# A two-layer decoder on one core: attention probabilities transposed by VectorE in 32x32 blocks, performer sums with tokens on partitions

**Profiler page.** The page is one execution under the profiler, slowest core; times in us unless marked ns, Lnnn a source line. Parts: engine busy times, 40 slices in busy tenths (PEclk is TensorE's granted clock), DMA queues, the critical chain, the costliest instruction groups (busy, mean ns, idle before and its releaser), DMA issues.

```text
span 1394.7 us, 27872 instructions
## 1 busy us (share of the span) xinstructions
PE 1303.8 (93%) x10554; PEld 1014.1 (73%) x10554; DVE 737.2 (53%) x1799; ACT 746.2 (54%) x2641; POOL 450.3 (32%) x565
## 2 busy tenths in 40 slices
PE   4598999999999999999999999999999999999967
PEld 3466786867778686777868777786867778686755
DVE  3346373655647365564746556473655647364343
ACT  3446464564646556464655646465564646554242
POOL 1142333342333334233332423233242323324222
PEclk8699999999999999999999999999999999999977
DMA  8500000000000000000000000000000000000000
GB/s 291 179 5 5 5 5 1 13 1 12 2 9 5 1 13 1 12 2 9 5 2 12 1 12 2 9 5 2 12 1 8 6 9 6 5 1 5 1 5 4
DMA packets 19155, 23.92 MB, mean 17 GB/s; under 512 B 4816, under 2 KB 16848, under 8 KB 19024
## 3 DMA queue, kind: packets, MB, share of 16 engines
q1 hardware_dynamic: 19024, 22.13, 4.8%
HBM read 20.03 MB, written 2.10 MB: 16 GB/s over the span
## 4 chain that ended last, share of the span: by engine, by line
PE 84%; DVE 9%; ACT 3%; issue 1%; POOL 1%; DVEq 0%
PE ps L574 21%; PE ps L602 8%; PE ps L444 7%; PE ps L730 7%; PE ps L438 7%; PE ps L740 6%; PE ps L463 4%; PE ps L454 4%; PE ps L471 4%; PE ps L750 3%; PE ps L432 3%; PE ps L753 2%; DVE b_xT L1177 2%; PE ps L632 2%; DVE b_xT L1059 2%
## 5 line engine op out<-in xcount | busy, mean ns | idle before, releaser
L574 PE MATMUL ps<-wmoe,m_wx 128*128 128x384 f32 x1024 | 351.0, 491 | 1.2 <-issue 1.0
L574 PEld LDWEIGHTS ps<-wmoe,m_wx 128*128 128x128 f32 x1024 | 188.2, 190 | 123.5 <-issue 7.4
L826 ACT ACTIVATE a_probs<-a_probs,a_nmax 128x128 f32<-128x128 f32 x512 | 198.2, 389 | 115.2 <-DVE a_nmax L1054 113.0
L987 POOL TENSOR_TENSOR m_wx<-m_wbc,m_xT 128x512 f32<-128x512 f32 x128 | 162.4, 1269 | 216.8 <-PE ps L574 177.8
L1048 DVE TENSOR_TENSOR a_probs<-ps,mask 128x512 f32<-128x512 f32 x128 | 86.2, 683 | 86.4 <-PE ps L454 86.4
L1002 POOL TENSOR_TENSOR f_gu<-f_gu 128x384 f32<-128x384 f32 x96 | 97.3, 1027 | 85.5 <-ACT f_gu L908 85.5
L602 PE MATMUL ps<-wmo,m_wbc 128*128 128x256 f32 x512 | 117.5, 383 | 0.0
L994 POOL TENSOR_TENSOR m_wbc<-m_wbc,m_aoT 128x512 f32<-128x512 f32 x64 | 79.3, 1272 | 110.3 <-ACT m_aoT L819 110.3
L730 PE MATMUL ps<-f_xT,wgu 128*128 128x128 f32 (+1 forms) x768 | 102.2, 282 | 7.7 <-ACT f_xT L819 7.1
L602 PEld LDWEIGHTS ps<-wmo,m_wbc 128*128 128x128 f32 x512 | 94.8, 190 | 13.6 <-issue 0.4
L730 PEld LDWEIGHTS ps<-f_xT,wgu 128*128 128x128 f32 (+1 forms) x768 | 91.2, 185 | 14.6 <-ACT f_xT L819 10.9
(11 more groups left out here) (251 smaller groups left out, 2385.4 us busy)
## 6 DMA issues: line engine op xcount, KB each, us to landing
wmoe<-in_moe_qkv SPq DMA_DIRECT2D x8, 768.0 KB, 9.6
a_xin<-in_x SPq DMA_DIRECT2D x16, 128.0 KB, 2.1
a_cx<-in_ctx SPq DMA_DIRECT2D x16, 128.0 KB, 2.1
wmo<-in_moe_o SPq DMA_DIRECT2D x1, 2048.0 KB, 21.1
out<-f_res SPq DMA_DIRECT2D x16, 128.0 KB, 2.0
wgu<-in_f_gu SPq DMA_DIRECT2D x1, 1408.0 KB, 8.8
wqkv<-in_w_qkv SPq DMA_DIRECT2D x1, 768.0 KB, 5.9
wb<-in_f_b SPq DMA_DIRECT2D x1, 704.0 KB, 9.4
```

The costliest lines, as they stand in the source:

```text
L574: mm = nc.tensor.matmul(b[:, 0:3 * H0], M.wx[:, n % RING, j * P:(j + 1) * P], wmoe[:, c, G * g + j, :], start=(n == 0 and j == 0), stop=(n ...
L826: a = nc.scalar.activation(p, p, ACT.Exp, bias=S.nmax[:, 4 * j + n:4 * j + n + 1], accum_out=S.rsum[:, h:h + 1])
L987: nc.gpsimd.tensor_tensor(M.wx[:, n % RING, :].rearrange("p (j t) -> p j t", j=G), M.wbc[:, g, :].rearrange("p (j t) -> p j t", j=G), M.xT ...
```

**Timings so far.**

| | us |
|---|---|
| time, median of 3 | 1396.61 |
| the profiled execution's own time | 1396.55 |
| its span | 1394.7 |
| TensorE busy | 1303.8 (93%) |
| TensorE weight load busy | 1014.1 (73%) |
| VectorE busy | 737.2 (53%) |
| ScalarE busy | 746.2 (54%) |
| GpSimd busy | 450.3 (32%) |

**Reference program.**

```python
x = ln(x + causal_attention(x))              # A: 16 heads of 16
x = ln(x + causal_attention(x, ctx, ctx))    # A: cross attention, causal too
x = ln(x + experts(x))                       # M: 16 gated experts around one attention
x = ln(x + causal_attention(x))              # B: 16 query heads, 4 key heads
# B with C: performer attention on ctx
q_prime = relu(einsum('bhnd,fd->bhnf', q, Wqf))
k_prime = relu(einsum('bhnd,fd->bhnf', k, Wkf)) * attention_mask[:, None, :, None]
kv = einsum('bhnf,bhne->bhfe', k_prime, v)
out = einsum('bhmf,bhfe->bhme', q_prime, kv) / (einsum('bhmf,bhf->bhm', q_prime, k_prime.sum(2))[..., None] + 1e-08)
x = ln(x + out @ Wo.T + bo)
x = ln(x + swiglu_with_top2_lora(x))         # F: 704 wide, 6 chunks of 128
```

**Modification.** The head-by-head transposes on TensorE and the copies behind them are gone; VectorE transposes the ten 32x32 blocks of the lower triangle, for all 16 heads at once, into a buffer `probsT` that three attentions share and that is zero elsewhere. The performer's numerator and denominator come from one set of matmuls with tokens on partitions, and the averaged result is transposed and copied. The softmax reciprocals are taken of 16 sums and spread by a copy. The q splits and the context features move from VectorE to ScalarE, the token mask to a multiplication of the values on GpSimd. The FFN buffer `F.gu` has three chunks in place of six. All order tables and PSUM banks are new.

```diff
+ND = HW + 2
+GU = 3
+LOWER = [(a, b) for a in range(G) for b in range(a + 1)]
...
+        probsT = sb("probsT", [P, G, BANK])
...
-        F.gu = sb("f_gu", [P, 2, FC, 3, P])
+        F.gu = sb("f_gu", [P, 2, GU, 3, P])
...
+                nc.vector.memset(probsT[:, :, :], 0.0)
...
-                def probs_turned(S, step, k, j):
-                    pe.wait_ge(S.prob, nth(S.prob, G * k + j + 1))
-                    b = opened(step, S.probT_sb, G * k + j + 1)
-                    for h in range(4):
-                        mm = nc.tensor.transpose(b[:, h * P:(h + 1) * P], S.probs[:, j, h * P:(h + 1) * P], ident)
-                    mm.then_inc(S.probT_ps, 1)
...
-                                                      S.probs[:, g, o:o + P], start=(par == 0), stop=(par == 1),
+                                                      probsT[:, g, o:o + P], start=(par == 0), stop=(par == 1),
...
-                    den, num = opened("B nd", B.den_sb, 1, 0), opened("B nd", B.oT_sb, 2, 1)
-                    for b, kv in ((den, C.kdb), (num, C.kvb)):
...
+                    b = opened("B nd", B.o4_sb, 1)
+                    for m in range(NP):
+                        c, g = m // G, m % G
+                        mm = nc.tensor.matmul(b[:, ND * m:ND * (m + 1)], fq[:, g, c * P:(c + 1) * P], C.kvb[:, m, :], start=True, stop=True)
                     mm.then_inc(B.num_ps, 1)
 
+                def b_o4_turned():
+                    pe.wait_ge(B.o4_sb, nth(B.o4_sb, 1))
+                    turned(opened("B oT", B.oc_sb, 1), B.o4, B.o4_ps)
...
-                def probs_copied(S, step, k, j):
-                    copied(S.probs[:, j, :], bank(f"{step}.{j}")[:, :], S.probT_ps, G * k + j + 1, S.probT_sb)
...
                 def a_q():
                     act.wait_ge(A.q_ps, nth(A.q_ps, 1))
+                    if A.turn:
+                        act.wait_ge(A.y_sb, nth(A.y_sb, 0))
...
+                def q_split(S, src, need, n, done):
+                    act.wait_ge(need, nth(need, n))
+                    nc.scalar.activation(S.qe[:, :, :], two(src), ACT.Copy, scale=even)
+                    nc.scalar.activation(S.qo[:, :, :], two(src), ACT.Copy, scale=odd).then_inc(done, 1)
...
                 def f_base(f):
                     act.wait_ge(F.base_ps, nth(F.base_ps, f + 1))
+                    if f >= GU:
+                        act.wait_ge(F.down_ps, nth(F.down_ps, f - GU + 1))
...
+                def probs_turned(S, k, half):
+
+                    dve.wait_ge(S.prob, nth(S.prob, G * (k + 1)))
+                    if half == 0:
+                        if taken:
+                            dve.wait_ge(*taken.pop())
+                        taken.append((S.pv_ps, nth(S.pv_ps, k + 1)))
+                    for a, b in LOWER[5 * half:5 * half + 5]:
+                        rows, cols = slice(32 * a, 32 * a + 32), slice(32 * b, 32 * b + 32)
+                        v = nc.vector.transpose(probsT[cols, :, :].rearrange("p g (h q) -> p (g h) q", q=P)[:, :, rows],
+                                                S.probs[rows, :, :].rearrange("p g (h k) -> p (g h) k", k=P)[:, :, cols])
+                    v.then_inc(S.probT_sb, 1)
...
                 def sums_spread(S, k):
                     dve.wait_ge(S.prob, nth(S.prob, G * (k + 1)))
-                    nc.vector.reciprocal(heads(S.rep[:, :]), S.rsum[:, :].unsqueeze(2).broadcast_to([P, NH, HD])).then_inc(S.rep_sb, 1)
+                    then(nc.vector.reciprocal(S.rsum[:, :], S.rsum[:, :]))
+                    nc.vector.tensor_copy(heads(S.rep[:, :]), S.rsum[:, :].unsqueeze(2).broadcast_to([P, NH, HD])).then_inc(S.rep_sb, 1)
```

VectorE's new table, without its first line:

```diff
+M6 nm | F7 lg | A5 tp1.1 | F7 rt | B6 va | A5 rr1 | C6 kb | F7 xm | A5 y1 | F7 l.0 | F7 l.1 | F7 l.2 | A5 nm1
+B6 mk.0 | A4 va | B6 mx.0 | B6 mk.1 | B6 mk.2 | M5 rt | F7 l.3 | B6 mk.3 | F7 l.4 | B6 mx.1 | F7 l.5 | B6 mx.2 | F7 z
+B6 mx.3 | A4 mk0.0 | A4 mx0.0 | A4 mk0.1 | A4 mk0.2 | A4 mx0.1 | A4 mk0.3 | A4 mx0.2 | A4 mx0.3 | B6 rr | B6 tp.0
+B6 tp.1 | F7 y | A4 rr0 | B6 on | A4 tp0.0 | B6 y3 | A4 tp0.1 | B6 nm3 | F7 nm | A4 on | A4 y0 | M5 mx | A4 nm0
+B6 o4 | A4 mk1.0 | A4 mx1.0
```

More of the change, by code:

```diff
@@ L38 @@
 ORDER_PE = """
[L39 to L43, removed]
@@ L44 @@
-F7 l.3@0 | B6 q@2 | A5 oT@6 | B6 v@3 | B6 k@4 | F7 l.4@7 | F7 l.5@4 | B6 sc@6251 | A4 xT0@7 | M5 xT@4 | M5 lg@7
-F7 d.0@60 | F7 d.1 | A4 v@5 | F7 d.2 | F7 d.3 | F7 d.4 | A4 q@7 | M5 wT@4 | F7 d.5 | F7 z | B6 pT.0@2 | B6 pT.1@6
-B6 pT.2@1 | B6 pT.3@4 | M5 wb@3052 | A4 k@6 | B6 rT@1 | B6 pv@3
+M6 e.1 | M6 e.2 | M6 e.3 | M6 e.4 | B7 rT@7 | B7 pv@5 | M6 e.5 | B7 pj@5 | M6 e.6 | M6 e.7 | A5 rT@5 | A5 pv0@4
+B7 xT4@3 | M6 qkT@6 | A5 pj@1 | B7 q4@7 | M6 s@0 | B7 fq@4367 | C6 k@2 | M6 pT@3 | A5 xT@0 | B7 nd@5 | M6 ao@6
@@ new lines @@
+A5 sc1@0347 | C6 v@1 | B7 oT@5 | M6 o.0@0 | B7 pj4@3 | M6 o.1 | M6 o.2 | M6 o.3 | F7 xT@7 | C6 fk@3426 | F7 r@51
+F7 b.0@2 | F7 b.1@6 | F7 b.2@7 | B6 xT@0 | C6 kv@4 | B6 q@6 | B6 v@3 | A5 pv1@2 | B6 k@5 | A5 oT@7 | A4 xT0@0
+A4 cT@2 | F7 rT@6 | A4 q@0 | F7 b.3@2 | F7 l.0@1 | F7 l.1@3 | F7 l.2@4 | B6 sc@5716 | A4 v@4 | M5 xT@0 | F7 l.3@5
+M5 lg@4 | F7 b.4@3 | A4 k@7 | F7 l.4@1 | F7 d.0@04 | F7 d.1 | F7 d.2 | M5 wT@3 | F7 b.5@5 | F7 l.5@2 | M5 wb@7361
+F7 d.3 | F7 d.4 | F7 d.5 | A4 sc0@2735 | M5 e.0@0 | F7 z
@@ L54 @@
-F7 s.1 | F7 s.2 | B6 k | F7 s.3 | F7 s.4 | F7 s.5 | A4 xc0 | M5 sq
+M6 wc.0 | M6 wc.1 | B7 ex.1 | B7 ex.2 | B7 ex.3 | A5 ex0.0 | M6 wc.2 | A5 ex0.1 | A5 ex0.2 | A5 ex0.3 | B7 rc
+M6 wc.3 | M6 qc | A5 rc | B7 xc4 | M6 qkc | B7 q4 | M6 ex | B7 fr.0 | B7 fr.1 | B7 fr.2 | B7 fr.3 | M6 pc | A5 qx
+M6 ac | C6 k | B7 oc4 | A5 ex1.0 | A5 ex1.1 | A5 ex1.2 | A5 ex1.3 | F7 xc | C6 fr.0 | C6 fr.1 | C6 fr.2 | C6 fr.3
+F7 rx | F7 b.0 | F7 b.1 | F7 b.2 | B6 xc | A5 oc | B6 qs | B6 k | A4 xc0 | A4 cc | F7 rc | A4 q | F7 s.0 | F7 s.1
@@ L55 @@
+F7 s.2 | M5 sq | M5 xc | B6 ex.0 | M5 gx | F7 b.3 | A4 k | F7 b.4 | F7 s.3 | M5 wt | F7 b.5 | F7 s.4 | F7 s.5
 """
 ORDER_DVE = """
[L57 to L60, removed]
@@ L61 @@
-A5 nm1 | B6 mk.0 | B6 mx.0 | B6 mk.1 | B6 mk.2 | B6 mx.1 | B6 mx.2 | B6 mk.3 | M5 rt | B6 mx.3 | F7 z | F7 y | A4 va
-F7 nm
+A5 mk1.1 | A5 mx1.1 | A5 mk1.2 | A5 mx1.2 | M6 rs | A5 mk1.3 | B7 y4 | C6 v | A5 mx1.3 | B7 nm4 | M6 y | A5 tp1.0
+M6 nm | F7 lg | A5 tp1.1 | F7 rt | B6 va | A5 rr1 | C6 kb | F7 xm | A5 y1 | F7 l.0 | F7 l.1 | F7 l.2 | A5 nm1
+B6 mk.0 | A4 va | B6 mx.0 | B6 mk.1 | B6 mk.2 | M5 rt | F7 l.3 | B6 mk.3 | F7 l.4 | B6 mx.1 | F7 l.5 | B6 mx.2 | F7 z
+B6 mx.3 | A4 mk0.0 | A4 mx0.0 | A4 mk0.1 | A4 mk0.2 | A4 mx0.1 | A4 mk0.3 | A4 mx0.2 | A4 mx0.3 | B6 rr | B6 tp.0
@@ L63 @@
+B6 tp.1 | F7 y | A4 rr0 | B6 on | A4 tp0.0 | B6 y3 | A4 tp0.1 | B6 nm3 | F7 nm | A4 on | A4 y0 | M5 mx | A4 nm0
+B6 o4 | A4 mk1.0 | A4 mx1.0
 """
 ORDER_POOL = """
-M6 wx.0 | A5 xb | M6 wx.1 | M6 wx.2 | M6 wx.3 | B7 n3 | M6 wx.4 | A5 vc | M6 wx.5 | M6 wx.6 | M6 wx.7 | B7 xb | B7 n4
-A5 n0 | M6 wa.0 | M6 wa.1 | M6 wa.2 | M6 wa.3 | M6 n | F7 h.0 | F7 h.1 | A5 n1 | F7 h.2 | F7 h.3 | F7 h.4 | M5 rn
-F7 h.5 | F7 n
+M6 wa.0 | M6 wa.1 | M6 wa.2 | M6 wa.3 | B7 xb | B7 n4 | M6 n | C6 vm | A5 n1 | A4 xb | F7 h.0 | M5 rn | A4 vc | F7 h.1
@@ L68 @@
+F7 h.2 | F7 h.3 | F7 h.4 | F7 h.5 | M5 wx.0 | M5 wx.1 | M5 wx.2 | M5 wx.3 | M5 wx.4 | M5 wx.5 | M5 wx.6 | F7 n
+M5 wx.7 | B6 n3 | A4 n0
 """
 ORDER_SP = """
-C3 lm | A2 lx | A1 lc | F5 st
+F6 st | A2 lx | C4 lm | A1 lc
 """
@@ L201, in decoder @@
         C.cxT = [sb(f"c_cxT{n}", [P, KC, P]) for n in range(CTX)]
-        C.vm, C.tokmask = sb("c_vm", [P, NP, VW]), sb("c_tokmask", [P, 1])
-        C.kvb, C.kdb = sb("c_kvb", [P, NP, HW]), sb("c_kdb", [P, NP, HW])
+        C.vb, C.vm, C.tokmask = sb("c_vb", [P, NP, VW]), sb("c_vm", [P, NP, VW]), sb("c_tokmask", [P, 1])
+        C.kvb = sb("c_kvb", [P, NP, ND])
         B.kT, B.va = B.xT, sb("b_va", [P, 4, 2, HW])
         B.rep = B.xT[:, :, :].rearrange("p c n -> p (c n)")
-        B.den = B.rep
+        B.o4 = B.rep
         F.res = sb("f_res", [P, D])
-        F.gu = sb("f_gu", [P, 2, FC, 3, P])
+        F.gu = sb("f_gu", [P, 2, GU, 3, P])
         F.rm, F.rmT = sb("f_rm", [P, 4, E1 * R1]), sb("f_rmT", [P, 4, P])
@@ L220, in decoder @@
         A.score_ps, A.masked, A.nmax_sb, A.prob = counts(A, score_ps=8, masked=8, nmax_sb=8, prob=8)
-        A.probT_ps, A.probT_sb, A.pv_ps, A.rep_sb = counts(A, probT_ps=8, probT_sb=8, pv_ps=2, rep_sb=1)
+        A.probT_sb, A.pv_ps, A.rep_sb = counts(A, probT_sb=4, pv_ps=2, rep_sb=1)
         A.repT_ps, A.repT_sb, A.oT_sb, A.proj_ps = counts(A, repT_ps=1, repT_sb=1, oT_sb=1, proj_ps=1)
@@ L232, in decoder @@
         M.wa_sb, M.mo_ps, M.y_sb, M.ln_var, M.ln_rstd, M.x_sb = counts(M, wa_sb=4, mo_ps=4, y_sb=1, ln_var=1, ln_rstd=1, x_sb=1)
-        C.mask_ld, C.k_ps, C.k_sb, C.v_ps, C.v_sb = counts(C, mask_ld=16, k_ps=1, k_sb=1, v_ps=1, v_sb=1)
+        C.mask_ld, C.k_ps, C.k_sb, C.v_ps, C.v_sb, C.vm_sb = counts(C, mask_ld=16, k_ps=1, k_sb=1, v_ps=1, v_sb=1, vm_sb=1)
         C.fk_ps, C.fk_sb, C.kv_ps, C.kv_sb = counts(C, fk_ps=4, fk_sb=4, kv_ps=1, kv_sb=1)
```

(104 more changed lines are left out.)

16 lines of the change are left out of this document (removed).

**Predicted.** The prediction took TensorE to bound the kernel: 1396.6 us less 108.8 of probability transposes is 1288, plus about 16 of waits, one per sequence, gives 1304 us, range 1278 to 1345.

**Outcome.** Faster: a run takes 3.9% less time than it did.

The changed kernel takes 1342.18 us (median of 4 runs, 1341.53 to 1343.02) against 1396.62: a ratio of 0.961, 95% interval 0.9598 to 0.9621. The profiled execution took 1341.93 us, its span is 1340.1 us, 54.6 less than before.

The account below looks back on a forecast made before the run.

Parts of the forecast that it names:

- VectorE takes the block transposes and stays below TensorE: In the attentions: 480 block transposes at 679 ns, 326 us; VectorE goes from 737 to about 940 us, near 73% of span.
- the new latency would show as about 1 us of wait per sequence: First decoder and cross attention: transposes wait for all sixteen exponentials (9.2 us), then take 6.8 us; about 16 us added.
- the saving per sequence could be taken sixteen times: Whole run on TensorE: all 108.8 us of removed probability transposes come off 1396.6 us, leaving 1288 before waits.
- the performer sums are a draw on TensorE: Performer numerator and denominator, 10.4 us each, become 128 short matmuls and 32 transposes, again about 20 us.
- less TensorE work is less time as long as the others keep up: TensorE, busy 233.61 of 240 us mid-run, sets the time if other engines and the chain through one sequence keep up.
- The strongest way to slower: VectorE's 32x32 transposes take 1.36 us, giving it about 1266 us of work and a time of about 1420 us.

**Why the prediction came out right in direction and 38 us too low.**

The main cause of the outcome: TensorE bounds the steady part and lost its probability transposes. With 768 idle transposes put back into the changed kernel, the period from one sequence to the next rose from 75.66 to 81.00 us and the time from 1342 to 1431 us. The whole change shortened the period from 81.62 to 75.66 us, 71.6 us over the twelve even intervals between the first and the thirteenth sequence; the start gave back 31.5 us, and the end brought 14.5 more. The time of 1342.18 us lies inside the stated range, 1278 to 1345 us, but close to its upper end.

- **That VectorE takes the block transposes and stays below TensorE** held. The estimate from a reduction of the same length was 679 ns each, measured 701; VectorE came to 980 us, 40 more than forecast and 73% of the span. With four fifths of the transposes left out the period fell only by 0.8 us.
- **That the new latency would show as about 1 us of wait per sequence, because the loop through the first decoder attention and the cross attention must fit the shorter period**, failed. TensorE's idle time in a period fell, from 81.62 x (240 - 233.61)/240 = 2.2 us to 75.66 x (240 - 236.88)/240 = 1.0 us. The value matmuls, which wait for the block transposes, stood 0.4 us in a period (waits view of the kernel after, 316 to 1080 us, ten times):

```profile
PE ps L465 <- issue: 4.2, 10, 0.4
```

- **That the saving per sequence could be taken sixteen times** is the term that was mis-sized. The sum, 108.8 us saved and 16 added, is 5.8 us a sequence, and the period did fall by 5.96; sixteen times that is 95 us, but the span lost 54.6. Twelve shares arrived, 71.6 us. In place of the other four, 23.8 us, the start lost 31.5 us and the end gained 14.5, together a loss of 17; for the start and the end the sum had no term. While the pipeline fills, TensorE waits anyway, and the longer path of the first sequence counts: its last residual sum came at 238.9 us in place of 207.4. Of the 31.5 us, 21.3 are idle time of TensorE, and 10.2 are busy time at a lower mean clock (0.84 for 0.91). With a fifth of the block transposes the sum came at 219.8, so 19 of the 31 us are the other four fifths.
- That 5.8 and 5.96 agree is in part luck. The transposes alone were worth 5.34 us of the period in the new tables; the performer sums, forecast as a draw, cost 1.54 us (measured in the kernel before), and the rest of the change, not split further, brought 2.16 us that the sum did not have.

The timeline of the kernel after has the longest wait of the start, in the cross attention of the first sequence: the block transposes on VectorE, then the value matmuls on TensorE, which stood for 15 us from the last scores on, 7.2 of them beside these transposes:

```profile
53.75 7.16 DVE L1071 STREAM_TRANSPOSE probsT<-a_probs 32x512 f32<-32x512 f32 x10 [2.38 <-ACT a_probs L819]
```

```profile
61.01 1.94 PE L465 MATMUL ps<-probsT,a_vc 128*32 128x128 f32 x32 [14.99 <-issue]
```

The order of VectorE's table adds little at the fourth attention of the first sequence, as far as this timeline shows:

```profile
155.03 7.16 DVE L1071 STREAM_TRANSPOSE probsT<-b_probs 32x512 f32<-32x512 f32 x10
...
165.63 3.55 DVE L1071 STREAM_TRANSPOSE probsT<-a_probs 32x512 f32<-32x512 f32 x5
169.21 0.42 DVE L1185 TENSOR_TENSOR b_x<-ps,b_x 128x256 f32<-128x256 f32 x1
...
170.34 3.58 DVE L1071 STREAM_TRANSPOSE probsT<-a_probs 32x512 f32<-32x512 f32 x5
173.95 0.41 DVE L1049 TENSOR_SCALAR b_x<-b_x,b_mv,b_rstd 128x256 f32<-128x256 f32 x1
```

Besides its own 7.2 us of transposes (`b_probs`), its residual sum and its norm (`b_x`) stand behind 7.1 us of transposes of a later sequence (`a_probs`). But the projection that the sum adds ended only at 168.79 us, and GpSimd's factor of the norm at 171.21, so this order held them for 0.4 and 2.7 us. TensorE's table has 14.9 us of expert matmuls of the second sequence ahead of this attention's value matmuls; these began at 164.07 us, 1.9 us after the last transpose that they need. The remaining 12 us of the start stay open: neither the order of the tables nor the lower clock was tried by itself.

- **That the performer sums are a draw on TensorE** failed by itself: 128 matmuls were counted at 0.12 to 0.2 us; each is two records of 130 ns, 33.2 us in all, with 5.6 more for the transposes of the result, against 20.8. An old matmul was two records too, at 41 ns. Put alone into the kernel before, the performer change cost 22 us. Inside the changed kernel it still pays: with the old sums there the time was 1352, 10 more, because the old sums bring back a 1.75 us reciprocal on VectorE, and TensorE waits 1.5 us a period for what stands behind it.
- **That less TensorE work is less time as long as the others keep up** was right for the new tables and not for the old ones. The kernel before without any probability transposes, on any engine, took 1362 us: 1.9 us a period of the 6.5 removed. A new wait of 1.7 us appeared in each period, and behind it the granted clock was at the lower level (0.50 over 4 us in the period looked at). So in the changed kernel the removal paid only together with the rest of the change, new order tables included, for which the prediction had no term; the tables were not tried apart from the rest.

The strongest way to slower, a block transpose at half the rate of the reduction (1.36 us), did not occur: it took 701 ns.

**What to carry to other kernels.**

In a pipeline over many items, split the sum in three: the steady intervals, where the bounding engine's work counts, and the start and the end, where the path of one item counts; an operation moved off the bounding engine can shorten the first and lengthen the second. Work taken from the bounding engine under a fixed order can open new waits, so read the waits of that engine after, not its work alone. A part that costs the bounding engine work may still pay if it shortens an operation that the same engine waits for elsewhere, so price a part in the order it will run in.

**What the hardware did that was not expected.**

In the kernel before with its probability transposes left out, one wait of 1.7 us in each period brought a stretch at 1.2 GHz. Timeline, TensorE, two sets of eight projection matmuls of the same kind, ahead of the wait and behind it:

```profile
592.57 1.05 PE L438 MATMUL ps<-a_xT,wqkv 128*128 128x128 f32 x8
...
597.61 2.09 PE L562 MATMUL ps<-m_p,sel 32*128 32x128 f32 x32 [1.71 <-DVE a_va L1068]
599.63 2.08 PE L438 MATMUL ps<-a_xT,wqkv 128*128 128x128 f32 x8
```

The second set took 2.08 us for 1.05, so this set alone lost 1.03 us to the clock, on top of the 1.71 us of idle time.

In the changed kernel a VectorE operation on 16 elements per partition took a median of 1.02 us, where the same operation before always took 0.17 to 0.18. The timeline has it beside a GpSimd multiplication; GpSimd first, then VectorE, which ends as the second of the two GpSimd operations does:

```profile
591.44 1.96 POOL L1010 TENSOR_TENSOR f_gu<-f_gu 128x384 f32<-128x384 f32 x2
```

```profile
592.42 1.02 DVE L1123 TENSOR_SCALAR m_sm<-m_sm 128x16 f32<-128x16 f32 x1
```

In the first sequence, before the first of these GpSimd operations had run, it took 0.17 us in the changed kernel too. The Trainium skill, "SBUF — State Buffer", section "Who interferes with whom", calls the pair of ports that VectorE and GpSimd share an exclusive lock; this trace agrees with it, with 0.85 us lost on a 0.17 us operation, but that the lock is the reason was not tried.
